# TensorE's attention rounds of a two-layer graph network, from a hardware loop to written-out code

**Profiler page.** The page is one execution under the profiler, slowest core; times in us unless marked ns, Lnnn a source line. Parts: engine busy times, 40 slices in busy tenths (PEclk is TensorE's granted clock), DMA queues, the critical chain, the costliest instruction groups (busy, mean ns, idle before and its releaser), DMA issues.

```text
span 1134.6 us, 27288 instructions
## 1 busy us (share of the span) xinstructions
PE 1068.3 (94%) x11386; PEld 766.9 (68%) x11386; DVE 756.6 (67%) x1112; ACT 255.7 (23%) x509; POOL 106.2 (9%) x97
## 2 busy tenths in 40 slices
PE   7999888699999999999998988999999999999998
PEld 5555678699899999899998974444444444444443
DVE  6888687688888888889687889999831212121212
ACT  6888566410202020200001013333300000000000
POOL 2333000100000000000000013444310000000000
PEclk9999999899999999999999998999999999999999
DMA  6887477600000000000000012222111111111111
GB/s 223 292 282 263 161 263 263 214 1 0 32 0 31 0 31 0 31 0 31 1 1 29 0 49 75 93 91 84 66 65 47 48 46 47 47 51 43 47 46 38
DMA packets 30396, 88.75 MB, mean 78 GB/s; under 512 B 3232, under 2 KB 5392, under 8 KB 30347
## 3 DMA queue, kind: packets, MB, share of 16 engines
q1 hardware_dynamic: 26603, 81.23, 21.5%
q10 hardware_dynamic: 3744, 6.82, 1.6%
HBM read 74.36 MB, written 13.68 MB: 78 GB/s over the span
## 4 chain that ended last, share of the span: by engine, by line
PE 66%; DVE 15%; DMA 9%; issue 5%; ACT 4%; DVEq 1%; SPq 0%; POOL 0%; ACTq 0%; POOLq 0%
PE ps L1354 26%; PE ps L1246 12%; PE ps L1244 12%; PE ps L1247 11%; DMA slots<-in_adj_dram 5%; DMA aux<-in_x_dram 3%; DVE stats L800 2%; DVE gap L809 2%; ACT slots L706 2%; DVE slots L981 2%; DVE work L915 1%; DVE work L1083 1%; DVE slots L1075 1%; DVE both L805 1%; PE ps L1162 1%
## 5 line engine op out<-in xcount | busy, mean ns | idle before, releaser
L915 DVE SCALAR_TENSOR_TENSOR work<-work,words,adjT 128x1664 f32<-128x1664 f32 x208 | 405.4, 1951 | 67.7 <-PE ps L1247 64.4
L1354 PE MATMUL ps<-slots,adjT 128*128 128x512 f16 x1352 | 294.6, 379 | 0.0
L1244 PE MATMUL ps<-slots,work 128*128 (+1 forms) x1352 | 241.5, 221 | 14.1 <-ACT slots L706 9.2
L1244 PE MATMUL ps<-work 128*128 (+1 forms) x1352 | 243.6, 222 | 9.5 <-DVE work L915 9.2
L1246 PE MATMUL ps<-work 128*128 (+1 forms) x1352 | 242.0, 225 | 0.0
L1247 PE MATMUL ps<-work 128*128 (+1 forms) x1352 | 241.4, 221 | 0.0
L1354 PEld LDWEIGHTS ps<-slots,adjT 128*128 128x128 fp8e4 x1352 | 130.0, 96 | 164.5
L1246 PE MATMUL ps<-slots,work 128*128 (+1 forms) x1352 | 240.0, 224 | 0.0
L1247 PE MATMUL ps<-slots,work 128*128 (+1 forms) x1352 | 239.5, 220 | 0.0
L1118 DVE SCALAR_TENSOR_TENSOR work<-ps,rcnt,work 128x512 f32<-128x512 f32 x26 | 19.5, 751 | 232.2 <-PE ps L1354 232.2
L1244 PEld LDWEIGHTS ps<-slots,work 128*128 128x128 bf16 x1352 | 133.0, 98 | 17.9 <-issue 13.0
(11 more groups left out here) (139 smaller groups left out, 1148.6 us busy)
## 6 DMA issues: line engine op xcount, KB each, us to landing
slots<-in_adj_dram SPq DMA_DIRECT2D x25, 896.0 KB, 4.6
slots<-in_adj_dram SPq DMA_DIRECT2D x25, 767.5 KB, 5.0
z_rows<-work ACTq DMA_DIRECT2D x26, 256.0 KB, 2.0
work<-z_rows SPq DMA_DIRECT2D x26, 256.0 KB, 2.7
aux<-in_x_dram SPq DMA_DIRECT2D x25, 256.0 KB, 3.9
work<-in_x_dram SPq DMA_DIRECT2D x25, 256.0 KB, 2.7
out_dram<-work SPq DMA_DIRECT2D x25, 256.0 KB, 2.0
work<-r_rows SPq DMA_DIRECT2D x7, 832.0 KB, 4.3
```

Source lines behind the costliest of these rows:

```text
L915: nc.vector.scalar_tensor_tensor(out=Pt[:, s, :], in0=R[:, c, :], scalar=words[:, 1, h, ds(i + s * Q, 1)], in1=adjT[:, ds(i, 1), c * CW:(c ...
L1244: nc.tensor.matmul(acc(c, m), p_hi, high, start=(fst and m % TPB == 0), stop=False, skip_group_check=True)
L1354: ins = nc.tensor.matmul(ps[:, s, :], edges, y16[:, 0:H, j // 2 + j % 2 * Q, part, :], start=(j == 0 and part == 0), stop=(j == NT - 1 and ...
```

**Starting point.**

| what | value |
|---|---|
| median of 3 runs | 1137.54 us (1136.51 to 1138.97) |
| the profiled execution: time, span | 1136.41 us, 1134.6 us |
| TensorE busy | 1068.3 us (94%) |
| VectorE busy | 756.6 us (67%) |
| ScalarE busy | 255.7 us (23%) |
| chain that ended last, L1244, L1246, L1247 | 12%, 12%, 11% |
| 305 to 350 us, inside a middle round | TensorE busy 45.00, VectorE 40.28 of 45.00 us |
| queue of instruction fetches (q8) | 36 packets, 0.59 MB |
| mean granted TensorE clock | 0.985 of 2.4 GHz |

**Computes.**

```python
# layer 0, four heads of 128
h = relu(layernorm(x)) @ W                        # (3327, 4, 128)
s = (h * a_self).sum(-1);  n = (h * a_neighs).sum(-1)
scores = leaky((s.T[:, :, None] + n.T[:, None, :]) * adj, 0.2)
att = softmax(where(adj > 0, scores, -9e15), axis=-1)
x = x + einsum('hij,jhf->ihf', att, h)
# layer 1
h = relu(layernorm(x));  keep = first 64 neighbours of each row
nb_mean = keep @ h / max(count, 1)
x = x + leaky(h @ W_line.T + b_line) + where(count > 0, leaky(nb_mean @ W_nb.T + b_nb), 0)
```

**Modification.** Two `Fori` loops of TensorE's `round_` become Python loops, so that every iteration is written out as instructions of its own. In them `i` is a number: addresses (`ds(i + s * Q, 1)`) and the values waited for (`i * 2 + ...`) become constants. Nothing changes on the other engines, whose loops over the same steps (VectorE's from L993) were written out before. The functions called with `i` (`both_steps`, `adj_half`, `step`) are the same. The loop of the first round is the first of the two with `with_adj`.

```diff
@@ -1261,7 +1261,7 @@
                 if not with_w:
                     for s in range(2):
                         both_steps(0, s)
-                    with pe.Fori(1, Q - 1) as i:
+                    for i in range(1, Q - 1):
                         for s in range(2):
                             both_steps(i, s)
                     for s in range(2):
@@ -1270,7 +1270,7 @@
                 pe.wait_ge(s_ev, (h * 2 + c) * OWN)
                 for s in range(2):
                     step(h, c, 0, s)
-                with pe.Fori(1, LATE) as i:
+                for i in range(1, LATE):
                     for s in range(2):
                         step(h, c, i, s)
                 for t in range(2 * LATE, NT):
```

**After the run.** Run time went down by 0.8%.

The kernel takes 1128.88 us, median of 4 runs (1127.63 to 1131.09), against 1138.26 us before (4 runs, 1136.51 to 1139.91). The ratio is 0.992, with a 95% interval of 0.9896 to 0.9944: 9.4 us faster. The profiled execution took 1127.76 us, the one before 1136.41.

A forecast was written before the change was run, and what follows sets the result against it. TensorE's instruction stream was taken to bound the attention rounds, with VectorE close to binding: 55 iterations x 0.085 = 4.7 us plus 16 x 0.13 = 2.1 us, together 6.8 us gained, so 1130.7 us, range 1126 to 1137.

The forecast's parts named there:

- The size of the hitch: Start of each looped TensorE iteration: about 0.15 us of 4.64 belongs to the loop; 71 iterations, full gain 10.7 us.
- branch and register work: TensorE's attention loops: claimed to be the 0.15 us per iteration that should vanish when written out.
- VectorE as the next limit: Middle rounds: VectorE's product pushes a pair of steps to 4.52 to 4.60 us, holding gains to 0.085 us per iteration.
- The rest of the next head's K·h: VectorE in the middle rounds, between two products: 0.48 us from its start to the next product's start.
- the second matmul's delay of 0.07 us: Pair of steps with two buffers: a late second matmul raises the least time from 4.46 to 4.53 us.
- The first round: It also feeds on casts, transposes and copies of VectorE and ScalarE, so nothing was counted for it.
- Code fetch as the way to the slow side: Straight code starves 82 former iterations by 0.25 us each: loss 20 less gain 7, 1151 us; slower by over 0.2%: 0.08.

**Why the prediction was right in time and direction, and which of its steps were not.**

The time came out at 1128.88 us, inside the range given (1126 to 1137), and on the side forecast; the forecast gain was 6.8 us and 9.4 were measured. Four of its steps missed, and two of the misses cancelled in part, so that the time came out this near is partly luck.

**The main cause.** TensorE's matmuls in the attention rounds follow each other every 0.058 us without a break, and in the looped kernel four instructions per iteration computed the addresses of K·h from the loop's register. They held the matmuls back by 0.15 us per iteration, 0.04 us each on the mean. With the loops and branches kept and only these addresses made constant (such a kernel reads wrong tiles of K·h), the kernel took 1123.66 us against 1135.45 (ratio 0.99); with two of the four made constant 1130.63 against 1135.52 (0.9949); with the first round left as a loop, all else written out, and a jump, a register step and a compare-and-branch added to every written-out iteration, it took 1125.74 (0.9898), and it reads the right tiles. With half as many branches and all addresses it took 1135.69 against 1135.45: no gain.

**The size of the hitch: right.** An iteration was put at 4.64 us with 0.15 of overhead, from the step time where code was already written out. The rows used give 2.26 for such a step (2.70 less 0.44), so 4.52 for a pair and 0.12 of overhead; the 2.25 and 4.49 that were written down came nearer to what was measured than the rows. Written out it takes 4.50 us, and a middle round is 1.70 us shorter (60.82 instead of 62.52), 0.155 for each of its 11 iterations.

**Its cause: wrong in part.** The prediction put it to "branch and register work". The branch costs nothing, as the run with half as many shows. With constant addresses the branch, the loop's register and the count registers together cost nothing either. Whether the count registers add to the delay while addresses are computed too was not tried. That changes nothing in the sum here, but it would have sent a next step the wrong way: unrolling the loop by two gains nothing. The Trainium skill (Runtime: NRT & Kernel Launch, Instruction fetch mechanics) says that a taken branch to code outside the window held on chip forces a fetch before execution goes on; here, with addresses constant, no branch left a gap between two matmuls, neither the one back to the head of the loop nor the jump ahead of each written-out iteration. The traces do not show whether any of their targets lay outside such a window.

**VectorE as the next limit: wrong.** The prediction held back a third of the gain, as VectorE's product was expected to be ready only for pairs of 4.52 to 4.60 us in the middle rounds. The measured pair is 4.50 us. Two terms were mis-sized. The rest of the next head's K·h was charged 0.48 us from its start to the next product's; that distance contained a wait for TensorE (for the product at 300.61 us the timeline names 0.18 us of it), and with TensorE faster it was 0.37 (318.12 to 318.49). And the second matmul's delay of 0.07 us was kept in the sum, although it was part of the hitch that was being removed. The rest of that sum fits: with a product 0.25 us after TensorE's last matmul, and TensorE able to start 2.02 later (1.87 and 0.15), it puts the least time of a pair at 4.46, and the measured 4.50 leaves 0.04 us. VectorE is close, but not there.

**The first round: wrong.** It was counted as nothing. With the first round alone written out the kernel took 1138.71 us against 1135.45, a ratio of 1.0027 (1.0012 to 1.0042), so this part of the change costs about 3 us. With that round left as a loop and all else written out, it took 1124.13 against 1135.45, ratio 0.9902. The round waits for loads of the adjacency, in a stretch where the DMA engines are three quarters busy; written out, its code comes as six more fetches in 70 us, and ScalarE's waits for the loads rise from 35.2 to 39.1 us in all. From its first matmul to the first of the second round it took 95.8 us in the kernel of the change and 95.6 with it alone written out, and 92.0 to 94.2 in the six kernels that loop it. That writing this round out costs time is shown; that the fetches are what delays the loads is argued, as no run changed the fetches alone.

**Code fetch as the way to the slow side: the mechanism exists, its place was wrong.** The prediction's strongest way to a slower kernel was that TensorE starves for straight code. In the middle rounds it did not: 936 matmuls in a row show no gap, while the fetch queue went from 36 packets and 0.59 MB to 82 and 1.34 MB. What came later instead were the loads that ScalarE waits for in the first round. The Trainium skill (Runtime: NRT & Kernel Launch, Instruction fetch mechanics) describes code as streamed in blocks of 16 KiB by a DMA queue of the engine's own; the trace agrees, 1.34 MB in 82 packets being 16.3 KB each.

**The balance.** The two profiled executions, before and after, differ by 8.65 us. These rows mark the start of the first round and of the second, first before and then after the change:

```profile
130.92 0.22 PE L1244 MATMUL ps<-work 128*128 128x129 f16 x1
...
224.33 0.27 PE L1244 MATMUL ps<-work 128*128 128x129 f16 x1 [5.03 <-DVE work L915]
```

```profile
129.96 0.22 PE L1244 MATMUL ps<-work 128*128 128x129 f16 x1
...
225.76 0.27 PE L1244 MATMUL ps<-work 128*128 128x129 f16 x1 [5.03 <-DVE work L915]
```

The new kernel began the first round 0.96 us earlier, by code that the change does not touch, and took 2.39 us longer for it (95.80 instead of 93.41). The second round, from its first matmul to its denominators, was 1.20 us shorter (61.14 instead of 62.34), the four middle rounds behind it 6.92 us together, and the last two 1.63 us (VectorE reads the denominators of these rounds at 286.67, 536.85 and 673.44 us before, and at 286.90, 530.16 and 665.12 after). With the lost 2.39 and the early 0.96 that is 8.3 of the 8.65 us; had every former iteration outside the first round given its 0.155 us, the rounds would have gained 11 us instead of 9.75.

What is missing there goes with the clock. At the start of the last round TensorE stands idle for about 4.4 us in both kernels, and then runs at 1.2 GHz, the lower of its two levels, for a while (starts 0.11 us apart). After the change this lasted longer: the 8 us from its first matmul have a mean granted clock of 0.69 instead of 0.81, and hold 99 matmuls instead of 112 (the rows of before, then of after).

```profile
609.67:617.67 8.00, 8.00 (x112) 7.89 (x113) 3.83 (x2) 0.00 (x0) 0.93 (x1) 0.81 0.01 2
```

```profile
601.67:609.67 8.00, 8.00 (x99) 8.00 (x100) 2.95 (x2) 0.00 (x0) 1.01 (x1) 0.69 0.00 0
```

Thirteen matmuls fewer at 0.058 us are 0.75 us. The second round likewise starts with 0.66 instead of 0.83 over its first 8 us, and 96 matmuls instead of 103, against which a wait for VectorE later in the round (0.63 us in the kernel before) is gone. Whether the change brings this about or it is scatter of single executions is not shown. So two misses stood against each other: about 4 us of gain held back for VectorE, and 2 to 3 us of loss in the first round not seen.

**What to carry to other kernels.**

Where an engine's queue runs without a pause, look at the distance of starts, not at busy time, and ask which instructions of the loop are not work. Here addresses computed from a loop's register cost 0.04 us each on the mean and branches nothing, so making the addresses constant was worth as much as writing the loop out, and a partial unroll that still computes them was worth nothing. Write out only loops that the engine's own pace sets: in the stretch paced by loads there was nothing to gain, and writing it out cost about 3 us. And when a wait is read as the cost of an operation, check whether part of that distance is itself a wait that the change will shorten.

**What the runs showed of the hardware.**

Address instructions between matmuls that follow each other every 0.058 us delay them: four per iteration by about 0.15 us, two by 0.05, none by 0. The delay does not stand behind each of them alike. In the first iterations of the round looked at, it stands whole at the head of the iteration, where a count and an address instruction follow the compare-and-branch, and the matmuls behind the second step's two address instructions are on time; the further 37 matmuls of a step, which use the same register, have the usual distance. With constant addresses the loop counter, the registers for semaphore counts, the compare-and-branch and the jump showed no cost at all in the same queue. Why one kind hides and the other does not was not tried.

A few more code fetches went with a delay of large loads that their bytes do not explain: six fetches of 16.3 KB are 0.1 MB, against 17.23 MB of other transfers in the same 70 us of the kernel with only the first round written out, and yet the waits grew by 3 to 4 us. In 130 to 200 us the eight fetches took 0.8% of 16 engines, that is 9 us of engine time or 1.1 us each. That a load lands late when one of its engines is held by such a block would fit the 4.4 to 5.5 us; this is argued from those numbers and was not isolated. In the rounds behind the first, which the loads do not pace, some 39 more fetches left no gap between matmuls in the round looked at.
